# Per-head key placement by DMA and a reordered token routing in an eight-stage transformer tower

### What is the reference?

```python
# L0_ffn / L1_ffn / L2_attn (softmax), L3_attn (decay in place of softmax), L1_attn (clipped spikes)
scores = jnp.einsum('bhtd,bhsd->bhts', q, k) * scale
attn = jax.nn.softmax(scores, axis=-1)
out = jnp.einsum('bhts,bhsd->bhtd', attn, v)
# routing in front of the experts: L0 top 2 of 64, L1 top 1 of 8, L2 top 2 of 8, L3 top 4 of 16
t = layernorm(x + out @ wo)
topv, topi = jax.lax.top_k(t @ Wg, TOP_K)
y = expert_mlp[topi](t)
```

### Which lines change?

The mask product is gone. `spread` is now four sequences (a whole chunk) wide and two chunks deep, is zeroed once per stage, and eight DMAs per chunk, one for each head, copy the head's 16 partitions of the keys (of the queries in l3a) into their block. The attention scale moves from the mask into the key copy on ScalarE. The normalised tokens of levels 0 to 2 are written straight into a staging buffer that has a place for every tile; the tags are written once at the start of the stage, and a second copy of the rows is made on ScalarE per chunk where each token has two experts. Level 3 keeps a ring, now of four chunks, shared by l3a and l3f_sh. The routing steps of a chunk follow one another by a table at other positions of the loop, and GpSimd sends a tile 14 tiles (12 in l3a) behind the attention instead of 15, in l3a every step instead of every second one, so that 12 tiles instead of 23 are left to l3f_sh. In l2o all sends of a chunk follow as soon as its slots are placed, between the steps of the norm.

```diff
-ROUTED_EARLY = 9
...
+ROUTE_SOFTMAX = {"statistics": (7, 1), "scale": (1, 2), "turn": (3, 2), "logits": (4, 2), "pick": (5, 2), "choose": (6, 2),
+                 "count": (7, 2), "positions": (0, 3), "place": (2, 3), "behind": 14}
+ROUTE_PLAIN = {"statistics": (3, 1), "scale": (5, 1), "turn": (6, 1), "logits": (7, 1), "pick": (0, 2), "choose": (1, 2),
+               "count": (2, 2), "positions": (4, 2), "place": (6, 2), "behind": 12}
...
-            spread = st.sb("spread", [P, 2, HEADS, P])
+            spread = st.sb("spread", [P, 2, HEADS, W])
...
-            every = 2 if route and route.r.k > 2 else 1
+            when = ROUTE_SOFTMAX if softmax else ROUTE_PLAIN
+            def due(what, c, k):
+                at, back = when[what]
+                return c - back if route and k == at and 0 <= c - back < NCH else None
             def tile_at(b):
-                m, rest = divmod(b - 15, every)
-                return m if sc and m >= 0 and rest == 0 else None
+                t = b - when["behind"]
+                return t if sc and t >= 0 else None
...
+                    for c in range(NCH):
+                        if c < 2:
+                            sp.wait_ge(sem["cleared"], c + 1)
+                        else:
+                            sp.wait_ge(sem["score"], 2 * G * (c - 1))
+                        sp.wait_ge(sem["k" if softmax else "q"], c + 1)
+                        for h in range(HEADS):
+                            own = slice(HD * h, HD * h + HD)
+                            sp.dma_start(spread[own, c % 2, h, :], moving[own, c % 2, :]).then_inc(placed_by_head[c % 2], 16)
+                        if source and c + source.AHEAD < NCH:
+                            source.fetch(sp, c + source.AHEAD)
...
-                        pe.wait_ge(sem["spread"], b + 1)
+                        c, g = b // G, b % G
+                        if g == 0 and half == 0:
+                            pe.wait_ge(placed_by_head[c % 2], 16 * HEADS * (c // 2 + 1))
                         if n >= 2:
                             pe.wait_ge(sem["exp" if direct else "score_read"], n - 1)
                         if half == 0:
-                            pe.wait_ge(sem["q" if softmax else "k"], b // G + 1)
-                        mm(ps_s[:, half, :], stationary[:, b // G % 2, P * (b % G):P * (b % G) + P],
-                           spread[:, b % 2, UNIT * half:UNIT * half + UNIT, :], start=True, stop=True).then_inc(sem["score"], 1)
...
-                        if route and k == 3 and 2 <= c:
-                            turn_routed(c - 2)
+                        if due("positions", c, k) is not None:
+                            route_positions(due("positions", c, k))
+                        if due("turn", c, k) is not None:
+                            turn_routed(due("turn", c, k))
                         if self.wo and k == 4 and 1 <= c:
                             transpose_o(c - 1)
-                        if route and k == 4 and 3 <= c:
-                            route_positions(c - 3)
+                        if due("logits", c, k) is not None:
+                            route_logits(due("logits", c, k))
...
+                    def send(b):
+                        if b == 0:
+                            pool.wait_ge(core.zeroed, zeroed)
+                        if b % G == 0:
+                            pool.wait_ge(route.placed, b // G + 1)
+                        sc.send(pool, b)
...
+                    nc.gpsimd.memset(spread[:, 0, :, :], 0.0).then_inc(sem["cleared"], 1)
...
-                        if b >= 2:
-                            pool.wait_ge(sem["score"], 2 * (b - 1))
-                        one = moving[:, c % 2, P * (b % G):P * (b % G) + P].unsqueeze(1).broadcast_to((P, HEADS, P))
-                        nc.gpsimd.tensor_tensor(spread[:, b % 2, :, :], one,
-                                                head_mask[:, :].unsqueeze(2).broadcast_to((P, HEADS, P)),
-                                                ALU.mult).then_inc(sem["spread"], 1)
+                        if route and softmax and b % G == 0 and c >= 2:
+                            norm.rstd(pool, c - 2, c % 2)
+                        if route and not softmax and b % G == 2 and c >= 1:
+                            norm.rstd(pool, c - 1, (c - 1) % 2)
                         if source and b % G == 2 and c + 2 < NCH:
                             source.gpsimd(pool, c + 2)
-                        if self.norm_to is not None and b % G == 0 and c >= 2:
-                            norm.rstd(pool, c - 2, c % 2)
                         if tile_at(b) is not None:
-                            if tile_at(b) == 0:
-                                pool.wait_ge(core.zeroed, zeroed)
-                            pool.wait_ge(route.placed, tile_at(b) // G + 1)
-                            sc.send(pool, tile_at(b))
+                            send(tile_at(b))
...
-                        to = chunk(self.norm_to, c)
+                        to = route.rows(c)
...
-                        if self.norm_to is not None:
-                            if k == 7 and c >= 1:
-                                statistics(c - 1)
-                            elif k == 2 and c >= 2:
-                                scale(c - 2)
-                        if route:
-                            if k == 6 and c >= 2:
-                                route.pick(dve, c - 2)
-                            elif k == 7 and c >= 2:
-                                route.index(dve, c - 2)
-                            elif k == 0 and c >= 3:
-                                route.choose(dve, c - 3)
-                            elif k == 1 and c >= 3:
-                                route.count(dve, c - 3)
-                            elif k == 5 and c >= 3:
-                                route.place(dve, c - 3)
-                        if n % 2 and n < NU and tile_at(n // 2 + 1) is not None:
-                            sc.vector(dve, tile_at(n // 2 + 1))
+                        if due("statistics", c, k) is not None:
+                            statistics(due("statistics", c, k))
+                        if due("scale", c, k) is not None:
+                            scale(due("scale", c, k))
+                        if due("place", c, k) is not None:
+                            route.place(dve, due("place", c, k))
+                        if due("pick", c, k) is not None:
+                            route.pick(dve, due("pick", c, k))
+                            route.index(dve, due("pick", c, k))
+                        if due("choose", c, k) is not None:
+                            route.choose(dve, due("choose", c, k))
+                        if due("count", c, k) is not None:
+                            route.count(dve, due("count", c, k))
...
+        for j in range(self.sc.chunks if self.r.k <= 2 else 0):
+            self.sc.tag(dve, j)
...
 class Scatter:
-    STAGED = 4
-    def __init__(self, core, st, r, x_rows, first=0):
-        self.core, self.nc, self.r, self.x_rows, self.first = core, core.nc, r, x_rows, first
-        self.staged = st.sb("staged", [P, self.STAGED, r.k, P + 1])
+    def __init__(self, core, st, r, x_rows=None):
+        self.core, self.nc, self.r, self.x_rows = core, core.nc, r, x_rows
+        self.chunks = NCH if x_rows is None else 4
+        self.staged = st.sb("staged", [P, self.chunks, G, r.k, P + 1])
         self.copied, self.tagged = st.sem("sc_copied"), st.sem("sc_tagged")
-        self.wrote = [st.sem(f"sc_wrote{k}") for k in range(self.STAGED)]
-    def free(self, eng, b):
-        n = b - self.first
-        if n >= self.STAGED:
-            eng.wait_ge(self.wrote[n % self.STAGED], 16 * self.r.k * (n // self.STAGED))
-    def place(self, b):
-        return (b - self.first) % self.STAGED
-    def scalar(self, act, b):
-        K = self.r.k
-        self.free(act, b)
-        self.nc.scalar.copy(self.staged[:, self.place(b), :, 0:P],
-                            self.x_rows[:, b:b + 1, :].broadcast_to((P, K, P))).then_inc(self.copied, 1)
-    def vector(self, dve, b):
-        self.free(dve, b)
-        self.nc.vector.tensor_copy(self.staged[:, self.place(b), :, P], self.r.tags[:, b, :]).then_inc(self.tagged, 1)
+        self.wrote = [st.sem(f"sc_wrote{k}") for k in range(self.chunks)]
+    def rows(self, j):
+        return self.staged[:, j, :, 0, 0:P]
+    def row(self, b):
+        return self.staged[:, b // G, b % G, 0, 0:P]
+    def free(self, eng, j):
+        if j >= self.chunks:
+            eng.wait_ge(self.wrote[j % self.chunks], 16 * G * self.r.k * (j // self.chunks))
+    def copy(self, act, j, ready=None):
+        K, at = self.r.k, j % self.chunks
+        if self.x_rows is None:
+            if K == 2:
+                act.wait_ge(ready, j + 1)
+                self.nc.scalar.copy(self.staged[:, at, :, 1, 0:P], self.rows(j)).then_inc(self.copied, 1)
+            return
```

(131 more changed lines are left out.)

230 lines of the change are left out of this document (107 added, 123 removed).

### Where does the old version spend its time?

One profiled execution on the slowest core, in us unless ns is written; L12 is line 12 of the kernel. 1 busy time (PEld: TensorE's weight loads), 2 busy tenths in 40 slices (PEclk: granted clock), 3 DMA queues, 4 the chain that ended last, 5 costly groups with the idle time before them and its releaser, 6 DMA issues. The chain is left out here.

```text
span 3591.9 us, 48747 instructions
## 1 busy us (share of the span) xinstructions
PE 2549.7 (71%) x14017; PEld 1975.3 (55%) x14025; DVE 1945.4 (54%) x5602; ACT 1237.4 (34%) x2869; POOL 1764.3 (49%) x1586
## 2 busy tenths in 40 slices
PE   0088999999788569943598484965053888669993
PEld 0065666666566469922376383644043666449993
DVE  8778888887447601179658316766065754301114
ACT  0134343333556335513256242431121110324551
POOL 3367575665335445523335254752666344364552
PEclk9999999999899689975699697985555765789997
DMA  9599400000000057610000150000154100117776
GB/s 142 113 124 125 54 1 9 0 10 1 7 1 17 23 171 211 186 53 2 9 2 11 62 162 27 1 4 7 51 146 117 34 13 16 38 53 228 224 225 162
DMA packets 291703, 255.12 MB, mean 71 GB/s; under 512 B 45337, under 2 KB 258239, under 8 KB 291264
## 3 DMA queue, kind: packets, MB, share of 16 engines
q1 hardware_dynamic: 263936, 210.86, 27.3%
q0 software_dynamic: 23360, 39.95, 3.4%
q10 hardware_dynamic: 4224, 2.10, 0.2%
HBM read 170.57 MB, written 90.33 MB: 73 GB/s over the span
## 5 line engine op out<-in xcount | busy, mean ns | idle before, releaser
L1292 PE MATMUL l0a_ps_a<-s_zb,l0a_w 128*128 128x512 f32 x512 | 244.3, 604 | 13.6 <-DVE l0a_mid L1161 13.3
L986 POOL TENSOR_TENSOR l0a_spec<-l0a_prods 128x1024 f32<-128x1024 f32 x64 | 166.7, 2605 | 149.9 <-DVE l0a_prods L910 149.8
L2563 POOL DMA_INDIRECT returned<-l3f_ex_yout,l3f_ex_back x158 | 155.1, 982 | 65.4 <-issue 65.0
L2494 DVE TENSOR_SCALAR l3f_ex_back<-l3f_ex_xin 128x2 int32<-128x2 f32 x79 | 13.4, 169 | 288.9 <-PE l3f_ex_ps_o L2444 250.5
L1304 PEld LDWEIGHTS l0a_ps_o<-l0a_w,l0a_mid 128*128 128x128 f32 x1024 | 132.2, 192 | 65.9 <-issue 49.4
L2477 ACT ACTIVATE l3f_ex_mid<-l3f_ex_ps_u,l3f_ex_weights 128x256 f32<-128x256 f32 x316 | 123.7, 474 | 109.6 <-PE l3f_ex_ps_u L2434 109.6
L910 DVE TENSOR_TENSOR l0a_prods<-l0a_ps_a,s_kf 128x1024 f32<-128x1024 f32 x128 | 150.6, 1218 | 18.7 <-PE l0a_ps_a L820 9.5
L2444 PEld LDWEIGHTS l3f_ex_ps_o<-l3f_ex_weights,l3f_ex_mid 128*128 128x128 f32 x1264 | 153.5, 192 | 4.0
L2444 PE MATMUL l3f_ex_ps_o<-l3f_ex_weights,l3f_ex_mid 128*128 128x128 f32 x1264 | 153.9, 275 | 0.0
L2563 POOL DMA_INDIRECT returned<-l0f_ex_yout,l0f_ex_back x128 | 125.7, 982 | 53.6 <-issue 53.1
L2434 PE MATMUL l3f_ex_ps_u<-l3f_ex_xt,l3f_ex_weights 128*128 128x256 f32 x632 | 151.9, 384 | 0.0
(11 more groups left out here) (672 smaller groups left out, 7459.2 us busy)
## 6 DMA issues: line engine op xcount, KB each, us to landing
l3f_ex_weights<-in_L_ffn_packed_dram SPq DMA_DIRECT2D x79, 514.0 KB
l0f_ex_weights<-in_L_ffn_packed_dram SPq DMA_DIRECT2D x64, 514.0 KB
slots_in<-zero SPq DMA_DIRECT2D x1, 24897.0 KB, 210.7
l1f_ex_weights<-in_L_ffn_packed_dram SPq DMA_DIRECT2D x23, 514.0 KB
l3f_ex_xin<-slots_in SPq DMA_DIRECT2D x79, 129.0 KB
slots_in<-zero SPq DMA_DIRECT2D x1, 8256.0 KB, 80.3
l0f_ex_xin<-slots_in SPq DMA_DIRECT2D x64, 129.0 KB
returned<-zero SPq DMA_DIRECT2D x1, 8192.0 KB, 103.1
```

The costliest lines, as they stand in the source:

```text
L986: nc.gpsimd.tensor_tensor(self.spec[:, k, :, :, :].rearrange("p m g n -> p m (g n)"), pairs[:, :, 0, :], pairs[:, :, 1, :], ALU.add).then_ ...
L1292: last = nc.tensor.matmul(self.ps_u[:, t, part, :], self.w1[:, col:col + P], self.xt[:, i % 2, :], start=True, stop=True)
L2563: nc.gpsimd.indirect_dma_start(core.returned[0:last_row + 1, :], bass.IndirectOffsetOnAxis(back[:, k, t:t + 1], 0), yout[:, k, t, :], None ...
```

### How long did it take before?

| | |
|---|---|
| time, median of 3 runs | 3577.14 us (3576.47 to 3593.74) |
| the profiled execution's own time | 3593.82 us |
| its span | 3591.9 us |
| mean granted clock of TensorE | 0.838 of full speed |
| TensorE matmul busy | 2549.7 us (71%) |
| VectorE busy | 1945.4 us (54%) |
| ScalarE busy | 1237.4 us (34%) |
| GpSimd busy | 1764.3 us (49%) |

### What happened to the run time?

New time over old: 0.9427, so faster.

The kernel after takes 3378.1 us (median of 4 runs, 3363.42 to 3378.83), the kernel before 3576.8 us: 0.9427 of it, 95% interval 0.9387 to 0.9467, 199 us less. The profiled executions differ by more, 3376.6 against 3591.9 us of span, because the one of before lies 17 us above its median; a difference between stages read from them can be too large by part of that. Profiled executions of the same stage code in two later runs show how far one stage can move by itself: the level-0 loop took 201.8, 205.9 and 206.1 us, the level-2 attention 192.8, 189.8 and 192.5.

A forecast was written before the change was run, and what follows sets the result against it. The prediction held that no engine bounds the whole kernel, so the change is worth what it frees in six stages: 20+10+33+25+20+30+12+12 = 162 us less, giving 3415 us, range 3345 to 3480 us.

The forecast's parts named there:

- The tails of the level-0 and level-1 expert attention: After the last scores: a staging place for every tile and, at level 1, half the sends save 20 and 10 us.
- The output stage of level 2: Sends that start with the first slots and never restage end 33 us earlier; VectorE waited 59.2 us for landed places.
- The spiking attention: Level 1: 32 mask products of 685 ns, 22 us of VectorE work, go away; 25 us with the shorter start.
- The softmax loops: Level-0 and level-1 expert attention: weight loads wait 10.8 us for the product at level 0; 10 us saved in each.
- The level-2 attention: It hardly waits for the mask product: 0 us; each stage's first chunk sees its eight DMAs, about 2 us.
- Level 3: Level-3 attention and shared experts: 30 us from a denser TensorE stream, 12 from a shorter tail, 12 from half the tiles.
- The shorter tail: End of the level-3 attention, before the shared experts: 12 us less.
- the clock: Level-3 attention: a denser TensorE stream could keep the granted clock above 0.59, worth 30 us.
- The forecast way to slower: Placements land late; TensorE waits some 7 us in each of 40 chunks, 280 us, about 3695 us; chance of slower 0.04.

### Why was the prediction right, and where its reasons were not?

The prediction was 3415 us, 162 us less; 3378.1 us was measured, 199 us less. The change is two changes, and each is worth about half. With the keys placed by DMA alone the kernel took 3475.19 us (99 us less than the 3574.58 us of before on that chip), with the new routing alone 3491.88 us (83 us less, with a stall of 40.1 us of VectorE at the start of the output stage of level 2, where the kernel after has 10.2, that no step of the routing explains). The largest pieces are l3a, the level-3 attention, 78 us shorter with the placement alone, and the output stage of level 2, 53 us shorter through the routing. That the sum came within 37 us is in part luck: it was right in what is freed and in which stages, but several of its reasons did not hold, one term did not come at all, and its errors partly cancel.

**The tails of the level-0 and level-1 expert attention, from the last score to the expert stage: 20 and 10 us forecast, 22 and 15 measured.** The amounts hold, the reason only by half; that the first came out so near is luck. The prediction let each send wait for a staging copy and each copy for a place that has landed. With a wait for the landing of the tile four before put in front of the sends of the new kernel the time is unchanged, 3378.25 us. What the sends waited for was the copy, because it stood behind other routing steps in the in-order queues of VectorE and ScalarE: holes of 10.67, 10.24 and 3.51 us between GpSimd's sends, which are 1.28 us apart otherwise. Whether the larger buffer or the new order of the steps closed them was not tried apart. (The trace has 31 sends in the level-0 tail, more than the 14 tiles counted.)

**The output stage of level 2: 33 us forecast, 53 measured.** This term was mis-sized the most. The prediction read VectorE's 59.2 us of waiting for landed places as the cost and early sending as the cure. That wait cost nothing: beside it GpSimd's sends followed one another without a gap. With the old late sends in the new kernel the stage still took 159.9 us, against 151.5 and, before, 204.9. Early sending gave 8 us, since the sends delay the norm steps that share their queue. The traces put the other 45 us into three parts: 21 behind the last slots (before, GpSimd stood 20.65 us in front of 28 tiles until the first of their copies was made; with late sends in the new kernel it goes on at once), 14 between the first and the last slots (56 us before, 42 with late sends), where TensorE now turns two chunks ahead instead of one, and 10 before the first slots. None of the three was tried by itself.

**The spiking attention: 25 us forecast, 16 in the stage and 4 before it measured.** VectorE's busy time fell from 110 to 79 us, more than the 22 us of its own products; the stage fell only from 114 to 98. VectorE was busy for nearly all of it before and is for 80% of it now, so it no longer sets all of the pace.

**The softmax loops: 10 and 10 us forecast, 18 and 14 measured, 16 and 12 with the placement alone.** The prediction priced a wait of TensorE for the product. In the level-1 loop a product that nobody reads, put beside the placement, gave the whole 12 us back though no other engine waits for it, so there running it is enough; in the level-0 loop it gave back 5 of 16, no more than the 4 us by which that loop differs between runs of the same code. The new routing alone shortens the two loops too, by 9 and 13 us, and with both changes the level-1 loop is no shorter than with either.

**The level-2 attention: 0 forecast, 3.6 us slower measured.** The first chunk's eight transfers take 5.05 us to issue; from the first copy of the queries to the first score it is 8.9 us where it was 4.5. The prediction had 2 us per stage, and did not put them into its sum. Part of the 3.6 us is not this start: in another run of the same stage code, with the same 8.9 us, the stage was only 0.6 us slower, at a granted clock of 0.96 where this one had 0.89 and the kernel before 0.97.

**Level 3: 54 us forecast (30 in the loop, 12 in its tail, 12 in the shared experts), 71 measured.** l3a fell by 47 us and the shared experts by 24. The shorter tail did not come: from the last score of l3a to the first activation of the shared experts it is 48.3 us before and 47.0 after. The loop up to the last score gave 46 us, and the shared experts twice their term. The prediction named the clock, and by the rows that is most of what the placement gives in l3a: the same matmuls took TensorE 239 us at a granted clock of 0.64 before and 177 us at 0.83 with the placement alone, 62 of 78 us. 0.5 is the lower of the two levels, 1.2 GHz; in the kernel before the rows are 0.89 in the first 66 us of l3a, with TensorE busy for 62 of them, and 0.59 in the next 199, with TensorE busy for 172. What it missed is the contention between VectorE and GpSimd. With GpSimd's product VectorE's additions to h took 464 ns, without it 294. A product that nobody reads, put beside the placement, made l3a 41 us longer, 26 of them in matmuls at a clock of 0.75, with the additions at 575 ns; so the work alone is enough to slow the stage and the clock with it. How the 78 us divide between this and TensorE's waits for the product stays open. The Trainium skill, "SBUF — State Buffer", section "Who interferes with whom", states that a VectorE instruction with two SBUF inputs contends with a GpSimd instruction that reads SBUF, and that one with at most one SBUF input outside the 2-port modes does not. By that rule the additions should slow and the products with a PSUM input should not; the traces agree: 294, 464 and 575 ns for the addition, 686 to 689 ns for the product on PSUM in every kernel.

**What the routing costs in level 3 was not foreseen.** With the placement in both, the new routing makes l3a longer, 249.7 us against 218.4 (239.8 in a run of the same level-3 code, 244.6 in one that also waits for landings), and the shared experts 24 us shorter. On level 3 it is worth between 3 us of gain and 7 us of loss. Whether the order of the steps, the denser sends or the one copy per chunk costs this was not tried. With the product on GpSimd it is worse: l3a took 308.0 us, TensorE waiting 50 us for products behind sends.

The forecast way to slower, placements that land late in every chunk, did not happen: TensorE waits for them once per stage, 6.3 us in the level-0 loop. The terms were short by 20 us in the output stage of level 2, 17 in level 3, 11 in the softmax loops and 7 in the tails, and too large by 5 in the spiking attention and 4 in the level-2 attention; by the stages of the two traces that makes 46 us, by the medians 37, as the profiled execution of before was 17 us above its median.

### What carries over to other kernels?

A wait row says who was idle, not what it cost: before crediting a wait, look in the timeline for a hole on the engine whose work ends the stage, and then in the queue of the engine that ended the hole for what stood in front. A tensor product on GpSimd beside a busy VectorE can be paid twice, in the waits for it and in VectorE operations with both inputs in SBUF (here 464 against 294 ns and 480 against 345); copying fixed blocks with the idle DMA engines removed both for 3 to 4.4 us more at the start of a softmax stage. And work moved between stages that share an in-order queue has to be judged on both stages: here 24 us gained in one were 21 to 31 us lost in the other.

### What did the runs show of the hardware?

- GpSimd issues an indirect DMA of 128 rows of 516 bytes every 1.28 us (0.97 us and 0.30 us between), while those before are still in flight; each lands after about 2.3 us.
- SyncE needs 0.59 us (median) to issue one transfer of 16 partitions within SBUF, 5.05 us for eight in a row.
- Clearing 128x4096 elements takes GpSimd 3.51 us in f32 and in bf16 alike; VectorE clears the bf16 tile in 1.77 us.
- Beside GpSimd products of 128x1024 f32 a VectorE addition of 128x128 with both inputs in SBUF takes 464, 575 or 844 ns on average instead of 292 to 294, the last with the product and the new order of the steps together.
